# A gated cross-attention and expert block on one core: gates by broadcast DMA, three accumulator banks per half, and clipping shared with ScalarE

## The chip, the cores and the metric

One core of one Trainium2 chip runs the whole block. The metric is the device time of one execution in microseconds (us); the median of three runs is 292.56 us before the change (291.83 to 294.69).

## The reference

There are 16 batches of 128 tokens of width 128. First comes masked 16-head cross attention (head width 8), added to x with a tanh gate; then a layer norm, an RMS norm, a router and an expert feed-forward stage, added with a second tanh gate. The change lies in the expert stage:

```python
logits = xn @ wg + bg                                   # 2048 tokens, 16 experts
vals, idx = jax.lax.top_k(logits, 4)
gates = jax.nn.softmax(vals, axis=-1)                   # gate_full: zero for experts not chosen
h = jnp.einsum('th,ehd->etd', xn, w1) + b1[:, None, :]  # every expert for every token
a = jnp.minimum(h[..., ::2], 7.0)
b = jnp.clip(h[..., 1::2], -7.0, 7.0)
s = a * jax.nn.sigmoid(1.702 * a) * (b + 1.0)
y = jnp.einsum('eti,eih->eth', s, w2) + b2[:, None, :]
t = jnp.einsum('eth,te->th', y, gate_full)
```

## The kernel before, in words

Each engine has its own hand-written instruction stream; semaphores order them. The attention stage (`step`, one call for each batch and three more to drain) takes about the first 137 us. Its last steps also rank the router's logits (`largest_gates`, `softmax_gates`, first for batches 0 to 11, then for 12 to 15), turn the gates into 32 rows of a table `gT` by transposes (`gates_T` L898, `evacuate_gates` L665), and split the first four experts' weights into two f16 parts (`expert_hi` L412 on ScalarE, `expert_lo` L313 on GpSimd and L631 on VectorE).

The expert stage has 4 groups of 4 batches (512 tokens), and 16 experts in each group, 64 steps k = 16n + e in all. In one step:

- TensorE, `up` L964: three f16 matmuls for the gated half into bank `p_ha` (banks 0 and 1 in turn), three for the linear half into `p_hb` (banks 2 and 3); `spread_gate` L974: one matmul of a selector with `gT`, which puts expert e's gate of every token on all 128 partitions, in `p_g` (banks 4 and 5); `down` L985, three steps behind (LAG = 3): three matmuls that add into `p_y` (bank 6). `product` L958 issues each three, so L960 to L962 stand for the up and the down matmuls alike.
- ScalarE, `group` L499: `silu` L507 from `p_ha` to SBUF, then `hidden_hi` L489 of the step before, which rounds `hid` to f16 (`hidh` L493).
- VectorE, `group` L790: a clip from below of the linear half with its bias, in place in PSUM (L794); `gated` = min(silu, cap) × gate (L798); `hid` = min(linear, cap) × gated (L803).
- GpSimd: `hidl` = hid − hidh (L357).

The order on each engine is that of its loop: VectorE clips step k, then multiplies it, then clips step k + 1. TensorE may write `p_ha` of step k when silu of step k − 2 is done, and `p_hb` when `hid` of step k − 2 is done (L970). Once per group there are two matmuls for the second bias (L996, L997, at e = 3), four transposes of the finished group (`tokens_out` L999, at e = 5), an evacuation on ScalarE (`collect` L495, at e = 3) and the output's scale and residual on VectorE (`finish` L785, after e = 6). In the first group, up to e = 11, each engine also splits the weights of expert e + 4. SyncE's queue loads everything before the expert stage, then waits for each finished group and stores it (L267).

Of the kernel before, what the change touches and what calls it, by code (L numbers as in the profile page):

```python
# [42 lines left out]
EARLY_EXPERTS = 4  # L43
EARLY_BATCHES = B - GROUP


def flamingo_block(nc, x, ctx_mem, seq_len, g_xattn, g_ffn, key_bias, norm_scale, wg, bg, w1, b1, w2, b2, out):
# [4 lines left out]
    with ExitStack() as stack:  # L52
# [54 lines left out]
        b1b = sb("b1b", [I, E])  # L107
        b2r = sb("b2r", [2 * E, D])
# [37 lines left out]
        hid = ring("hid", [I, N])  # L146
# [17 lines left out]
        GATE_TILES = ((0, 8, bank[4][:, :].bitcast(F16)), (8, 4, bank[5][:, :].bitcast(F16)), (12, 4, bank[7][:, :].bitcast(F16)))  # L164
        p_b1 = bank[7][:, 0:2 * E]

        p_ha, p_hb, p_g, p_y, p_out = bank[0:2], bank[2:4], bank[4:6], bank[6], bank[7]
# [27 lines left out]

        block = stack.enter_context(nc.Block())

# [44 lines left out]
        @block.sync  # L242
        def _(sp):
            def load(b, par):
                sp.dma_start(call[:, at(b, 2 * D)],
                             ctx_rows[:, bass.ds(b, 1), :].rearrange("p b d -> p (b d)")).then_inc(ctx_in[par], 16)
                sp.dma_start(xall[:, at(b)], x_rows[:, bass.ds(b, 1), :].rearrange("p b d -> p (b d)")).then_inc(x_in[par], 16)

            for b in range(2):
                load(b, b)  # L250
            for dst, src, s in ((ns[:, :], norm_scale.rearrange("(s o) -> s o", o=1), ns_in),
                                (b1r[:, :], b1, b1_in),
                                (b2r[0:E, :], b2, b2_in),
                                (b2r[E:2 * E, :], b2, b2_in),
                                (wgs[:, :], wg, wg_in),
                                (bgs[:, :], bg.rearrange("(o n) -> o n", o=1).broadcast_to([S, E]), bg_in)):
# [10 lines left out]
            for n in range(G):  # L267
# [7 lines left out]
        def _(pool):  # L275
# [76 lines left out]
            def group(n, first):  # L352
                for e in range(E):

                    k = E * n + e
                    pool.wait_ge(hidh_ready, k + 1)
                    nc.gpsimd.tensor_tensor(hidl[e % HID_SLOTS][:, :], hid[e % 2][:, :], hidh[e % HID_SLOTS][:, :],  # L357
                                            ALU.subtract).then_inc(hidl_ready, 1)
                    if first and e + EARLY_EXPERTS < E:
                        expert_lo(e + EARLY_EXPERTS)  # L360
# [5 lines left out]
        def _(act):  # L366
# [68 lines left out]

            def exponentials(part):
# [18 lines left out]
            def step(b, half, par, exists):  # L455
# [22 lines left out]
                if at_step(b, B + 2):  # L478
                    for e in range(EARLY_EXPERTS // 2, EARLY_EXPERTS):
# [8 lines left out]
            def hidden_hi(n, e):  # L488
# [4 lines left out]
                nc.scalar.activation(hidh[e % HID_SLOTS][:, :], hid[e % 2][:, :], ACT.Copy).then_inc(hidh_ready, 1)  # L493
# [5 lines left out]
            def group(n, first):  # L499
                for e in range(E):  # L500
# [4 lines left out]
                    if not early(k, 2):  # L505
                        act.wait_ge(gated_ready, k - 1)
                    nc.scalar.activation(silu[e % 2][:, :], p_ha[e % 2][:, :], ACT.Silu, bias=b1a[:, e:e + 1],  # L507
                                         scale=ALPHA / W_SCALE).then_inc(silu_ready, 1)
# [11 lines left out]
            act.wait_ge(b1_ready, 1)  # L520
            run_groups(act, group, tail)
# [3 lines left out]
        def _(dve):  # L525
# [200 lines left out]
            nc.vector.tensor_scalar(b1b[:, :], p_b1[:, E:2 * E], 1.0, W_SCALE, ALU.add, ALU.mult).then_inc(b1_ready, 1)  # L726
            dve.wait_ge(bg_in, 16)
# [62 lines left out]
            def group(n, first):  # L790
                for e in range(E):
                    par, k = e % 2, E * n + e
                    dve.wait_ge(hb_done, k + 1)
                    nc.vector.tensor_scalar(p_hb[par][:, :], p_hb[par][:, :], b1b[:, e:e + 1], W_SCALE * (1.0 - LIMIT),  # L794
                                            ALU.add, ALU.max).then_inc(lin_ready, 1)
                    dve.wait_ge(silu_ready, k + 1)
                    dve.wait_ge(g_done, k + 1)
                    nc.vector.scalar_tensor_tensor(gated[par][:, :], silu[par][:, :], SILU_CAP, p_g[par][:, :],  # L798
                                                   ALU.min, ALU.mult).then_inc(gated_ready, 1)
                    dve.wait_ge(gated_ready, k + 1)  # L800
                    if not early(k, 2):
                        dve.wait_ge(hidl_ready, k - 1)
                    nc.vector.scalar_tensor_tensor(hid[par][:, :], p_hb[par][:, :], W_SCALE * (1.0 + LIMIT), gated[par][:, :],  # L803
                                                   ALU.min, ALU.mult).then_inc(hid_ready, 1)
# [12 lines left out]
        def _(pe):  # L817
# [146 lines left out]
            def up(n, e):  # L964
                par, k = e % 2, E * n + e
                if early(k, E):
                    pe.wait_ge(w1lo_ready, k + 1)
                for j, (dst, free, done) in enumerate(((p_ha, silu_ready, ha_done), (p_hb, hid_ready, hb_done))):
                    if not early(k, 2):
                        pe.wait_ge(free, k - 1)  # L970
                    w = slice((2 * e + j) * I, (2 * e + j + 1) * I)
                    product(dst[par][:, :], w1h[:, w], w1l[:, w], xh[:, at(n, N)], xl[:, at(n, N)], True, True).then_inc(done, 1)

            def spread_gate(n, e):  # L974
# [5 lines left out]
                if not early(k, 2):  # L980
                    pe.wait_ge(gT_ready, 2 if early(k, E) else 3)
# [3 lines left out]
            def down(n, e):  # L985
# [8 lines left out]
                if e == 0:  # L994

                    nc.tensor.matmul(p_y[:, :], b2h[:, :], gT[0:2 * E, at(n, N)], start=False, stop=False)  # L996
# [56 lines left out]
```

## Time and profile before

| what | value |
|---|---|
| median of three runs | 292.56 us (291.83 to 294.69) |
| the profiled execution's own time | 291.93 us |
| its span, first to last instruction | 290.1 us |
| TensorE busy | 243.2 us, 84% |
| VectorE busy | 247.5 us, 85% |
| ScalarE busy | 186.5 us, 64% |
| GpSimd busy | 136.7 us, 47% |
| mean granted TensorE clock | 0.872 of full speed |

Busy times are summed over the span. A row of the timeline gives the start and the duration of one instruction, in us from the span's start; on one engine the next instruction can start a little before the duration of the one in front has ended, so the cost of an instruction in a row of work is the distance from start to start.

### The profile page before, as it was taken

Reading aid. Unit: us, or ns where it says so; the run is one execution under the profiler, and the core shown is the slowest. Engines: PE = TensorE matmul, PEld = TensorE weight load, DVE = VectorE, ACT = ScalarE, POOL = GpSimd, SP = SyncE. Lnnn points to the kernel's source line nnn. Section 1 sums busy time; section 2 is a strip of 40 time slices with the busy share of each in tenths; the row PEclk is TensorE's granted clock in tenths of the full one; section 3 lists DMA queues with packets and bytes.
Section 4 is the critical chain, followed back from the end, with each engine's and each line's share of the span. In section 5 each row is a group of like instructions: output and inputs, shape, how many; then the busy total and the mean of one; then the engine's idle time right before and its main releaser. Section 6 shows DMA issues by size and latency. Waiting matters only on the chain.

```text
span 290.1 us, 5882 instructions
## 1 busy us (share of the span) xinstructions
PE 243.2 (84%) x1978; PEld 131.1 (45%) x1978; DVE 247.5 (85%) x648; ACT 186.5 (64%) x378; POOL 136.7 (47%) x188
## 2 busy tenths in 40 slices
PE   0558778878889897856699999999999999999992
PEld 0345455555556664534234344444444444444430
DVE  5867888999998887486999999899998999989981
ACT  3457777888887876536889866556564565645551
POOL 2941333444443332236277775545554455444641
PEclk9999777777775757555999999999999999999998
DMA  3558700000000000000000000010000100001001
GB/s 74 171 144 260 232 1 2 3 3 0 2 3 2 1 2 0 2 1 0 0 2 1 1 2 1 0 38 0 1 0 3 36 0 0 2 0 37 2 0 36
DMA packets 10445, 7.77 MB, mean 27 GB/s; under 512 B 1664, under 2 KB 9904, under 8 KB 10416
## 3 DMA queue, kind: packets, MB, share of 16 engines
q1 hardware_dynamic: 9840, 7.39, 8.9%
q8 instruction: 16, 0.26, 0.4%
q14 instruction: 13, 0.11, 0.1%
q10 hardware_dynamic: 576, 0.01, 0.1%
HBM read 6.35 MB, written 1.05 MB: 26 GB/s over the span
## 4 chain that ended last, share of the span: by engine, by line
PE 60%; DVE 26%; issue 7%; POOL 4%; DMA 1%; ACT 1%; POOLq 0%; DVEq 0%
PE bank L960 11%; PE bank L962 11%; PE bank L961 11%; PE bank L874 6%; PE bank L827 4%; PE bank L838 4%; DVE bank L576 4%; PE bank L983 4%; DVE bank L794 3%; DVE gated L798 3%; PE bank L848 3%; DVE q2T L624 2%; PE bank L883 2%; DVE x1s L603 2%; DVE bank L595 2%
## 5 line engine op out<-in xcount | busy, mean ns | idle before, releaser
L357 POOL TENSOR_TENSOR hidl<-hid,hidh 128x512 f16<-128x512 f32 x64 | 74.1, 1158 | 65.7 <-ACT hidh L493 65.7
L507 ACT ACTIVATE silu<-bank,b1a 128x512 f32<-128x512 f32 x64 | 43.7, 683 | 40.3 <-PE bank L962 40.0
L794 DVE TENSOR_SCALAR bank<-bank,b1b 128x512 f32<-128x512 f32 x64 | 48.3, 754 | 6.0 <-PE bank L962 3.7
L960 PE MATMUL bank<-xh,w1h 128*128 128x512 f16 x128 | 49.0, 383 | 3.0 <-DVE hid L803 2.4
L402 ACT ACTIVATE prob<-bank 128x512 f32<-128x512 f32 x64 | 38.0, 594 | 17.7 <-PE bank L859 17.4
L961 PE MATMUL bank<-xh,w1l 128*128 128x512 f16 x128 | 48.8, 381 | 0.0
L962 PE MATMUL bank<-xl,w1h 128*128 128x512 f16 x128 | 48.8, 381 | 0.0
L493 ACT ACTIVATE hidh<-hid 128x512 f16<-128x512 f32 x64 | 40.2, 629 | 12.1 <-DVE hid L803 11.3
L576 DVE TENSOR_REDUCE bank<-bank 128x4 f32<-128x512 f32 x64 | 44.0, 693 | 3.3 <-PE bank L838 3.1
L803 DVE SCALAR_TENSOR_TENSOR hid<-bank,gated 128x512 f32<-128x512 f32 x64 | 44.3, 692 | 2.2
L798 DVE SCALAR_TENSOR_TENSOR gated<-silu,bank 128x512 f32<-128x512 f32 x64 | 43.3, 676 | 0.0
L838 PE MATMUL bank<-kqT 27*128 27x128 f16 x256 | 24.7, 257 | 9.4 <-DVE bank L576 8.3
L291 POOL TENSOR_TENSOR rs<-v,neg_half 128x2 f32<-128x2 f32 x16 | 11.2, 698 | 42.8 <-DVE v L619 42.8
L859 PE MATMUL bank<-q2T,kqT 29*128 29x128 f16 x256 | 26.2, 258 | 4.9 <-DVE q2T L624 4.9
L874 PE MATMUL bank<-prob,vst 128*32 128x128 f32 x512 | 28.9, 364 | 0.5 <-issue 0.4
L960 PE MATMUL bank<-hidh,w2h 128*128 128x512 f16 x64 | 24.3, 379 | 1.7 <-POOL hidl L357 1.7
L983 PE MATMUL bank<-gT,sel 128*128 128x512 f16 x64 | 24.3, 379 | 0.0
L961 PE MATMUL bank<-hidh,w2l 128*128 128x512 f16 x64 | 24.3, 379 | 0.0
L962 PE MATMUL bank<-hidl,w2h 128*128 128x512 f16 x64 | 24.3, 379 | 0.0
L286 POOL TENSOR_TENSOR rs<-rs,neg_half 128x1 f32<-128x1 f32 x16 | 8.8, 549 | 32.7 <-DVE rs L547 32.6
L838 PEld LDWEIGHTS bank<-kqT 27*128 27x128 f16 x256 | 14.5, 108 | 20.0 <-DVE bank L576 17.5
L960 PEld LDWEIGHTS bank<-xh,w1h 128*128 128x128 f16 x128 | 12.7, 99 | 22.5 <-DVE hid L803 6.6
(120 smaller groups left out, 408.7 us busy)
## 6 DMA issues: line engine op xcount, KB each, us to landing
call<-in_ctx_dram SPq DMA_DIRECT2D x16, 128.0 KB, 2.1
w1f<-in_L_ffn_w_dram SPq DMA_DIRECT2D x1, 2048.0 KB, 9.2
xall<-in_x_dram SPq DMA_DIRECT2D x16, 64.0 KB, 2.1
out_dram<-outb SPq DMA_DIRECT2D x4, 256.0 KB, 2.6
b2r<-in_L_ffn_b_dram SPq DMA_DIRECT2D x2, 8.0 KB, 3.0
len_i<-in_itok_Bx_dram ACTq DMA_DIRECT2D x1, 8.0 KB, 3.1
kb<-in_L_xattn_b_dram ACTq DMA_DIRECT2D x1, 0.5 KB, 3.2
gx<-in_g_xattn_dram ACTq DMA_DIRECT2D x1, 0.5 KB, 4.0
```

The lines of the kernel that those rows point to most:

```text
L357: nc.gpsimd.tensor_tensor(hidl[e % HID_SLOTS][:, :], hid[e % 2][:, :], hidh[e % HID_SLOTS][:, :], ALU.subtract).then_inc(hidl_ready, 1)
L493: nc.scalar.activation(hidh[e % HID_SLOTS][:, :], hid[e % 2][:, :], ACT.Copy).then_inc(hidh_ready, 1)
L507: nc.scalar.activation(silu[e % 2][:, :], p_ha[e % 2][:, :], ACT.Silu, bias=b1a[:, e:e + 1], scale=ALPHA / W_SCALE).then_inc(silu_ready, 1)
L576: nc.vector.tensor_reduce(p_mx[:, max_row(i):H:NB], p_max[i % 2][:, :].rearrange("p (j s) -> p j s", s=S), AX_X, ALU.max).then_inc(max_rea ...
L794: nc.vector.tensor_scalar(p_hb[par][:, :], p_hb[par][:, :], b1b[:, e:e + 1], W_SCALE * (1.0 - LIMIT), ALU.add, ALU.max).then_inc(lin_ready, 1)
L798: nc.vector.scalar_tensor_tensor(gated[par][:, :], silu[par][:, :], SILU_CAP, p_g[par][:, :], ALU.min, ALU.mult).then_inc(gated_ready, 1)
L803: nc.vector.scalar_tensor_tensor(hid[par][:, :], p_hb[par][:, :], W_SCALE * (1.0 + LIMIT), gated[par][:, :], ALU.min, ALU.mult).then_inc(h ...
L838: last = nc.tensor.matmul(p_max[i % 2][:, j * S:(j + 1) * S], kqT[par][r, 1, j, :], kqT[par][r, 0, j, :], start=True, stop=True)
L874: last = nc.tensor.matmul(p_pv[ROWS * j:ROWS * (j + 1), a, :], window, prob[par][:, i, j, :], start=k == 0, stop=k == 1)
L960: nc.tensor.matmul(dst, wh, ah, start=start, stop=False)
L961: nc.tensor.matmul(dst, wl, ah, start=False, stop=False)
L962: return nc.tensor.matmul(dst, wh, al, start=False, stop=stop)
```

## The change

`gates_T` also transposes the f32 gates to expert rows; ScalarE copies these to SBUF, SyncE stores them in a DRAM tensor laid out (expert, batch, token), and from step 8 on loads each step's 2 KB row to all 128 partitions, into eight slots of the SBUF tile `call`, which attention no longer needs. The matmul `spread_gate` stays for steps 0 to 7. Banks 4 and 5 then become the third bank of each half, and `hid` gets a third buffer; silu is written back to `p_ha`. In the experts 1, 4, 6, 9, 12 and 14 of groups 1 to 3 ScalarE clips the linear half from both sides by two Relu passes over `p_hb` in place of VectorE's instruction. The diff, cut:

```diff
+GATES_BY_PE = 8
+GATE_SLOTS = 8
+RING = 3
+CLIPS_BY_ACT = (1, 4, 6, 9, 12, 14)
...
+        def p_ha(k):
+            return bank[k % 2] if k < GATES_BY_PE else bank[(0, 1, 4)[(k - GATES_BY_PE) % RING]]
+        def p_hb(k):
+            return bank[2 + k % 2] if k < GATES_BY_PE else bank[(2, 3, 5)[(k - GATES_BY_PE) % RING]]
+        def last_user(k):
+            return k - 2 if k < GATES_BY_PE + 2 else k - RING
+        def gate_slot(k):
+            slot = k % GATE_SLOTS
+            return slot, call[:, at(slot, N)], k // GATE_SLOTS - GATES_BY_PE // GATE_SLOTS
...
+            def store_gates(first, count, row, column):
+                for b in range(count):
+                    rows = slice(row + b * E, row + (b + 1) * E)
+                    sp.dma_start(gates_dram[:, first + b, :], gate_rows[rows, at(column, S)]).then_inc(gates_stored, 16)
+            def load_gate(k):
+                n, e = k // E, k % E
+                slot, tile, turn = gate_slot(k)
+                if turn > 0:
+                    sp.wait_ge(gated_ready, k - GATE_SLOTS + 1)
+                source = gates_dram[e:e + 1, n * GROUP:(n + 1) * GROUP, :].rearrange("o b s -> o (b s)")
+                sp.dma_start(tile, source.broadcast_to([I, N])).then_inc(gate_in[slot], 16)
...
+            sp.wait_ge(gate_rows_ready, 1)
+            store_gates(0, 8, 0, 0)
+            store_gates(8, 4, 0, 1)
+            sp.wait_ge(gates_stored, 16 * EARLY_BATCHES)
+            sp.wait_ge(k_ready, B)
+            sp.wait_ge(v_ready, B)
+            for k in range(GATES_BY_PE, E * G):
+                if k == E:
+                    sp.wait_ge(gate_rows_ready, 2)
+                    store_gates(12, 4, 0, 2)
+                if k == E * (G - 1):
+                    sp.wait_ge(gates_stored, 16 * B)
+                load_gate(k)
+                if k >= 2 * E and k % E == E - 1:
+                    store_out(k // E - 2)
+            for n in (G - 2, G - 1):
+                store_out(n)
...
+            def gate_rows_out(part):
+                act.wait_ge(gT_done, part + 2)
+                if part == 0:
+                    nc.scalar.activation(gate_rows[0:GROUP * E, S:2 * S], p_gate_rows[1], ACT.Copy)
+                    nc.scalar.activation(gate_rows[:, 0:S], p_gate_rows[0], ACT.Copy).then_inc(gate_rows_ready, 1)
...
                 if at_step(b, B + 2):
+                    gate_rows_out(0)
                     for e in range(EARLY_EXPERTS // 2, EARLY_EXPERTS):
                         expert_hi(e)
...
+            def clip_top(n, e):
+                k = E * n + e
+                act.wait_ge(hb_done, k + 1)
+                nc.scalar.activation(p_hb(k)[:, :], p_hb(k)[:, :], ACT.Relu, bias=b1top[:, e:e + 1],
+                                     scale=-1.0).then_inc(clip_step, 1)
+            def clip_bottom(n, e):
+                act.wait_ge(clip_step, len(CLIPS_BY_ACT) * (n - 1) + CLIPS_BY_ACT.index(e) + 1)
+                nc.scalar.activation(p_hb(E * n + e)[:, :], p_hb(E * n + e)[:, :], ACT.Relu, bias=span[:, 0:1],
+                                     scale=-1.0).then_inc(lin_ready, 1)
...
+                    nc.scalar.activation(target[:, :], p_ha(k)[:, :], ACT.Silu, bias=b1a[:, e:e + 1],
                                          scale=ALPHA / W_SCALE).then_inc(silu_ready, 1)
+                    if clipped_by_act(n, e):
+                        clip_top(n, e)
                     if e >= 1:
                         hidden_hi(n, e - 1)
                     elif not first:
                         hidden_hi(n - 1, E - 1)
+                    if clipped_by_act(n, e):
+                        clip_bottom(n, e)
+                    if first and e == LAST_GATES + 2:
+                        gate_rows_out(1)
...
+                if m == 1:
+                    dve.wait_ge(gate_rows_ready, 1)
                 nc.vector.tensor_copy(gT[0:2 * E, n * S:(n + count) * S], p[0:2 * E, 0:count * S]).then_inc(gT_ready, 1)
...
+            dve.wait_ge(b1_ready, 1)
+            nc.vector.memset(span[:, :], 2.0 * W_SCALE * LIMIT)
+            nc.vector.tensor_scalar(b1top[:, :], b1b[:, :], -1.0, W_SCALE * (1.0 + LIMIT), ALU.mult, ALU.add).then_inc(b1top_ready, 1)
...
+                    if not clipped_by_act(n, e):
+                        dve.wait_ge(hb_done, k + 1)
+                        nc.vector.tensor_scalar(p_hb(k)[:, :], p_hb(k)[:, :], b1b[:, e:e + 1], W_SCALE * (1.0 - LIMIT),
+                                                ALU.add, ALU.max).then_inc(lin_ready, 1)
                     dve.wait_ge(silu_ready, k + 1)
...
+                        slot, gates, turn = gate_slot(k)
+                        dve.wait_ge(gate_in[slot], 16 * (turn + 1))
+                        nc.vector.scalar_tensor_tensor(gated[par][:, :], p_ha(k)[:, :], SILU_CAP, gates,
+                                                       ALU.min, ALU.mult).then_inc(gated_ready, 1)
                     dve.wait_ge(gated_ready, k + 1)
+                    if not early(k, RING):
+                        dve.wait_ge(hidl_ready, k - RING + 1)
+                    if clipped_by_act(n, e):
+                        dve.wait_ge(lin_ready, k + 1)
+                        nc.vector.scalar_tensor_tensor(hid[k % RING][:, :], p_hb(k)[:, :], W_SCALE * (1.0 - LIMIT),
+                                                       gated[par][:, :], ALU.add, ALU.mult).then_inc(hid_ready, 1)
...
+                if m > 0:
+                    last = nc.tensor.transpose(p_gate_rows[m][:, :], gate[:, n:n + count, :].rearrange("p b e -> p (b e)"), idf[:, :])
+                if m == 1:
+                    last = nc.tensor.transpose(p_gate_rows[0][:, :], gate[:, 0:8, :].rearrange("p b e -> p (b e)"), idf[:, :])
...
+                ha_free = silu_ready if k < GATES_BY_PE else gated_ready
+                for j, (dst, free, done) in enumerate(((p_ha(k), ha_free, ha_done), (p_hb(k), hid_ready, hb_done))):
+                    if last_user(k) >= 0:
+                        pe.wait_ge(free, last_user(k) + 1)
...
-                    spread_gate(n, e)
+                    if E * n + e < GATES_BY_PE:
+                        spread_gate(n, e)
```

## Rows read from the trace of the kernel before

**Rows 1.** The page's part 4: the chain that ended last, by engine.

```profile
PE 60%; DVE 26%; issue 7%; POOL 4%; DMA 1%; ACT 1%; POOLq 0%; DVEq 0%
```

**Rows 2.** Windows, 220 to 240 us: length, busy us of each engine, clock, DMA share, GB/s.

```profile
220.00:240.00 20.00, 20.00 (x96) 9.33 (x95) 18.29 (x28) 11.40 (x19) 10.28 (x9) 1.00 0.05 14
```

**Rows 3.** Timeline, one step late in the last group: start, duration, engine, instruction.

```profile
274.59 0.38 PE L960 MATMUL bank<-xh,w1h 128*128 128x512 f16 x1
...
275.89 0.38 PE L983 MATMUL bank<-gT,sel 128*128 128x512 f16 x1
...
276.75 0.38 PE L960 MATMUL bank<-xh,w1h 128*128 128x512 f16 x1
...
277.47 0.69 DVE L803 SCALAR_TENSOR_TENSOR hid<-bank,gated 128x512 f32<-128x512 f32 x1
277.60 0.69 ACT L507 ACTIVATE silu<-bank,b1a 128x512 f32<-128x512 f32 x1 [0.94 <-PE bank L962]
...
278.19 0.63 ACT L493 ACTIVATE hidh<-hid 128x512 f16<-128x512 f32 x1
278.25 0.76 DVE L794 TENSOR_SCALAR bank<-bank,b1b 128x512 f32<-128x512 f32 x1
...
278.90 1.16 POOL L357 TENSOR_TENSOR hidl<-hid,hidh 128x512 f16<-128x512 f32 x1 [1.00 <-ACT hidh L493]
```

**Rows 4.** Timeline of VectorE: steps 8, 12, 13, 15 and the last step.

```profile
159.79 0.67 DVE L798 SCALAR_TENSOR_TENSOR gated<-silu,bank 128x512 f32<-128x512 f32 x1
...
169.81 0.69 DVE L803 SCALAR_TENSOR_TENSOR hid<-bank,gated 128x512 f32<-128x512 f32 x1
170.42 0.75 DVE L794 TENSOR_SCALAR bank<-bank,b1b 128x512 f32<-128x512 f32 x1
...
175.75 0.69 DVE L803 SCALAR_TENSOR_TENSOR hid<-bank,gated 128x512 f32<-128x512 f32 x1
...
281.78 0.69 DVE L803 SCALAR_TENSOR_TENSOR hid<-bank,gated 128x512 f32<-128x512 f32 x1
```

**Rows 5.** Timeline of TensorE around the second bias and around the group's transposes.

```profile
218.26 0.38 PE L962 MATMUL bank<-hidl,w2h 128*128 128x512 f16 x1
...
219.11 0.39 PE L960 MATMUL bank<-xh,w1h 128*128 128x512 f16 x1
...
222.57 0.38 PE L983 MATMUL bank<-gT,sel 128*128 128x512 f16 x1
...
223.22 0.38 PE L960 MATMUL bank<-hidh,w2h 128*128 128x512 f16 x1
```

**Rows 6.** Groups of instructions: busy us, mean ns of one, idle before.

```profile
L787 DVE SCALAR_TENSOR_TENSOR outb<-bank,out_scale,res 128x512 f32<-128x512 f32 x4 | 3.0, 744 | 4.2 <-PE bank L1005 4.2
```

**Rows 7.** Timeline of ScalarE in the first group: two instructions with no wait between.

```profile
142.25 0.63 ACT L493 ACTIVATE hidh<-hid 128x512 f16<-128x512 f32 x1 [1.00 <-DVE hid L803]
...
142.79 0.42 ACT L418 ACTIVATE w1h<-w1f 128x256 f16<-128x256 f32 x1
```

**Rows 8.** DMA issues: times issued, KB each, us from issue to landing.

```profile
w1f<-in_L_ffn_w_dram SPq DMA_DIRECT2D x1, 2048.0 KB, 9.2
...
out_dram<-outb SPq DMA_DIRECT2D x4, 256.0 KB, 2.6
```

**Rows 9.** Timeline, the set-up on VectorE and the passage from attention to experts.

```profile
17.62 0.15 DVE L726 TENSOR_SCALAR b1b<-bank 128x16 f32<-128x16 f32 x1
...
126.44 0.69 PE L883 MATMUL bank<-idf,pvs 128*128 128x128 f32 x2 [0.50 <-ACT pvs L410]
...
134.49 0.42 ACT L418 ACTIVATE w1h<-w1f 128x256 f16<-128x256 f32 x1
...
135.24 0.61 PE L896 MATMUL bank<-wgs,xnT 128*128 128x16 f32 x2
...
135.97 0.31 ACT L419 ACTIVATE w2h<-w2f 128x128 f16<-128x128 f32 x1
...
137.59 0.26 ACT L439 ACTIVATE expo<-below 128x64 f32<-128x64 f32 x1 [1.31 <-DVE below L646]
```

More of the change, by code:

```diff
@@ L107, in flamingo_block @@
         b1b = sb("b1b", [I, E])
+        b1top = sb("b1top", [I, E])
+        span = sb("span", [I, 1])
+        gate_rows = sb("gate_rows", [D, 3 * S])
         b2r = sb("b2r", [2 * E, D])
@@ L145, in flamingo_block @@
         gated = ring("gated", [I, N])
-        hid = ring("hid", [I, N])
+        hid = ring("hid", [I, N], F32, RING)
         hidh = ring("hidh", [I, N], F16, HID_SLOTS)
@@ L164, in flamingo_block @@
         GATE_TILES = ((0, 8, bank[4][:, :].bitcast(F16)), (8, 4, bank[5][:, :].bitcast(F16)), (12, 4, bank[7][:, :].bitcast(F16)))
+        p_gate_rows = (bank[5][:, N // 2:N // 2 + S], bank[5][0:GROUP * E, N // 2 + S:N], bank[7][0:GROUP * E, N // 2:N // 2 + S])
         p_b1 = bank[7][:, 0:2 * E]
-        p_ha, p_hb, p_g, p_y, p_out = bank[0:2], bank[2:4], bank[4:6], bank[6], bank[7]
+        p_g, p_y, p_out = bank[4:6], bank[6], bank[7]
+        gates_dram = nc.dram_tensor("gates_dram", (E, B, S), F32, kind="Internal").ap()
         x_in, ctx_in = sems("x_in0 x_in1"), sems("ctx_in0 ctx_in1")
@@ L194, in flamingo_block, with clipped_by_act @@
         ysb_ready, oT_done, outb_ready, stored = sems("ysb_ready oT_done outb_ready stored")
+        gate_rows_ready, gates_stored, b1top_ready, clip_step = sems("gate_rows_ready gates_stored b1top_ready clip_step")
+        gate_in = [sem(f"gate_in{slot}") for slot in range(GATE_SLOTS)]
         block = stack.enter_context(nc.Block())
+        def p_ha(k):
[7 more added lines that the diff above has]
+            return slot, call[:, at(slot, N)], k // GATE_SLOTS - GATES_BY_PE // GATE_SLOTS
+        def clipped_by_act(n, e):
+            return n > 0 and e in CLIPS_BY_ACT
         def at(t, w=D):
@@ L265, in _, with store_out @@
             sp.dma_start(w2f[:, :].rearrange("p (e n) -> p e n", e=E), w2.rearrange("e h n -> h e n")).then_inc(w2_in, 16)
-            for n in range(G):
+            def store_gates(first, count, row, column):
[9 more added lines that the diff above has]
+                sp.dma_start(tile, source.broadcast_to([I, N])).then_inc(gate_in[slot], 16)
+            def store_out(n):
                 sp.wait_ge(outb_ready, n + 1)
@@ L356, in group @@
                     pool.wait_ge(hidh_ready, k + 1)
-                    nc.gpsimd.tensor_tensor(hidl[e % HID_SLOTS][:, :], hid[e % 2][:, :], hidh[e % HID_SLOTS][:, :],
+                    nc.gpsimd.tensor_tensor(hidl[e % HID_SLOTS][:, :], hid[k % RING][:, :], hidh[e % HID_SLOTS][:, :],
                                             ALU.subtract).then_inc(hidl_ready, 1)
@@ L434, in residual @@
                                      bias=rescale[par][:, 1:2]).then_inc(res_ready, 1)
+            def gate_rows_out(part):
[3 more added lines that the diff above has]
+                    nc.scalar.activation(gate_rows[:, 0:S], p_gate_rows[0], ACT.Copy).then_inc(gate_rows_ready, 1)
+                else:
+                    act.wait_ge(gT_ready, 3)
+                    nc.scalar.activation(gate_rows[0:GROUP * E, 2 * S:3 * S], p_gate_rows[2], ACT.Copy).then_inc(gate_rows_ready, 1)
             def exponentials(part):
@@ L492, in hidden_hi @@
                     act.wait_ge(down_done, k + 1 - HID_SLOTS)
-                nc.scalar.activation(hidh[e % HID_SLOTS][:, :], hid[e % 2][:, :], ACT.Copy).then_inc(hidh_ready, 1)
+                nc.scalar.activation(hidh[e % HID_SLOTS][:, :], hid[k % RING][:, :], ACT.Copy).then_inc(hidh_ready, 1)
+            def clip_top(n, e):
[7 more added lines that the diff above has]
+                                     scale=-1.0).then_inc(lin_ready, 1)
             def collect(n):
@@ L504, in group @@
                     act.wait_ge(ha_done, k + 1)
-                    if not early(k, 2):
-                        act.wait_ge(gated_ready, k - 1)
-                    nc.scalar.activation(silu[e % 2][:, :], p_ha[e % 2][:, :], ACT.Silu, bias=b1a[:, e:e + 1],
+                    if k < GATES_BY_PE:
+                        if not early(k, 2):
+                            act.wait_ge(gated_ready, k - 1)
+                        target = silu[e % 2]
+                    else:
+                        target = p_ha(k)
+                    nc.scalar.activation(target[:, :], p_ha(k)[:, :], ACT.Silu, bias=b1a[:, e:e + 1],
                                          scale=ALPHA / W_SCALE).then_inc(silu_ready, 1)
+                    if clipped_by_act(n, e):
+                        clip_top(n, e)
                     if e >= 1:
@@ L520, in _ @@
             act.wait_ge(b1_ready, 1)
+            act.wait_ge(b1top_ready, 1)
             run_groups(act, group, tail)
@@ L796, in group @@
                     dve.wait_ge(silu_ready, k + 1)
-                    dve.wait_ge(g_done, k + 1)
-                    nc.vector.scalar_tensor_tensor(gated[par][:, :], silu[par][:, :], SILU_CAP, p_g[par][:, :],
-                                                   ALU.min, ALU.mult).then_inc(gated_ready, 1)
-                    dve.wait_ge(gated_ready, k + 1)
[L801 to L804, printed above, removed]
+                    if k < GATES_BY_PE:
+                        dve.wait_ge(g_done, k + 1)
+                        nc.vector.scalar_tensor_tensor(gated[par][:, :], silu[par][:, :], SILU_CAP, p_g[par][:, :],
+                                                       ALU.min, ALU.mult).then_inc(gated_ready, 1)
+                    else:
+                        slot, gates, turn = gate_slot(k)
+                        dve.wait_ge(gate_in[slot], 16 * (turn + 1))
+                        nc.vector.scalar_tensor_tensor(gated[par][:, :], p_ha(k)[:, :], SILU_CAP, gates,
+                                                       ALU.min, ALU.mult).then_inc(gated_ready, 1)
@@ new lines, in group @@
+                    dve.wait_ge(gated_ready, k + 1)
+                    if not early(k, RING):
[4 more added lines that the diff above has]
+                                                       gated[par][:, :], ALU.add, ALU.mult).then_inc(hid_ready, 1)
+                    else:
+                        nc.vector.scalar_tensor_tensor(hid[k % RING][:, :], p_hb(k)[:, :], W_SCALE * (1.0 + LIMIT),
+                                                       gated[par][:, :], ALU.min, ALU.mult).then_inc(hid_ready, 1)
@@ L994, in down @@
                 if e == 0:
+                    if n == G - 1:
+                        pe.wait_ge(gT_ready, 3)
                     nc.tensor.matmul(p_y[:, :], b2h[:, :], gT[0:2 * E, at(n, N)], start=False, stop=False)
```

11 lines of the change are left out of this document (2 added, 9 removed).

## The prediction

> **What bounds the kernel now.** I read four views, from the coarse to the fine. The chain that ended last gives TensorE 60% of the span and VectorE 26%, with nearly no DMA and 1% of ScalarE [rows 1]: two engines take turns as the bound, so the question is where. The windows answer for the expert stage: between 220 and 240 us TensorE is busy for 20.00 of 20 us at a granted clock of 1.00 (the upper level, 2.4 GHz), VectorE for 18.29, ScalarE for only 11.40 [rows 2]. The timeline shows how the two engines stand to each other. One step of TensorE is ten matmuls of 512 columns in 276.75 − 274.59 = 2.16 us, so 0.216 us each from start to start. VectorE's clip at 278.25 starts 0.09 us after hid has ended at 278.16, where two instructions that wait for nobody overlap by 0.08 (170.42 against 170.50, [rows 4]): it waits for TensorE [rows 3]. One step of VectorE, where it waits for nobody, is three instructions in (175.75 − 169.81) / 3 = 1.98 us [rows 4]. So TensorE sets the pace at 2.16 us and VectorE's floor lies only 0.18 us under it. Whatever is taken from TensorE counts only until VectorE is the bound.
>
> The stretch on which the sum is made runs from the start of hid in step 15, 175.75, to its start in the last step, 281.78 [rows 4]: 106.0 us for 48 steps, groups 1 to 3. A check: 160 matmuls × 0.216 = 34.6 us for a group, and two insertions, the second bias with 0.85 − 0.216 = 0.63 and the transposes with 0.65 − 0.216 = 0.43 [rows 5], make 35.6 us, times three 106.9; VectorE enters the stretch behind TensorE and makes up the rest.
>
> **The matmul that goes.** In steps 16 to 63 a step has nine matmuls. TensorE then needs 144 × 0.216 + 1.06 = 32.2 us for a group, 96.5 for three. The third banks cost no instruction; they let TensorE stand a step further ahead, and the second-bias insertion no longer reaches VectorE at once.
>
> **What is late next: VectorE.** An unclipped step stays clip, gated, hid: 1.98 us. gated now reads a PSUM tile and an SBUF tile as hid does, so it may take hid's 0.69 in place of 0.67 [rows 4]; I take 1.99.
>
> **The six clipped steps.** The diff takes one instruction from VectorE, 0.66 us from start to start, and one might book 6 × 0.66 us for a group. I book nothing, for the order on ScalarE is silu(k), first Relu(k), hidh(k − 1), second Relu(k). hid(k) waits for the second Relu, that stands behind hidh(k − 1), and that waits for hid(k − 1). So from hid to hid there is a loop over two engines: hid to hidh 278.19 − 277.47 = 0.72 [rows 3], hidh to the next instruction 142.79 − 142.25 = 0.54 [rows 7], the second Relu for its full length, and about 0.03 to the next engine, as between hid's end at 278.16 and hidh [rows 3]. The trace has no Relu in place in PSUM. Its nearest row is silu, also 128x512 from PSUM with a bias by partition, 0.69 [rows 3]; the bounds are hidh's 0.63 below and VectorE's own in-place clip, 0.76, above [rows 3]. With 0.69 the loop takes 1.98 us: as much as an unclipped step. VectorE idles in it for some 0.6 us where its clip used to be. ScalarE's load is no limit: with 0.60 from start to start for silu and Relu (0.69 less the 0.09 by which hidh overlaps its follower), 16 × (0.60 + 0.54) + 12 × 0.60 + 0.6 for its evacuation = 26 us of a group.
>
> **The sum for a group.** 10 × 1.99 + 6 × 1.98 + finish, 0.744 [rows 6] less the usual 0.08 of overlap = 32.4 us, just over TensorE's 32.2. Three groups take 97.3 us in place of 106.0: −8.7 us.
>
> **The first group** keeps its pace. From step 8 TensorE loses its matmul there too, but VectorE is at its floor already (steps 12 to 15 at 1.98) and has the weight splits on top. No gain.
>
> **The passage into the expert stage** gets longer. TensorE's twelve gate transposes end at 135.24, when the router's matmul starts. Two f32 transposes of 128 columns are added; two took 0.69 at 126.44 [rows 9], so the router's result, for which VectorE waits ahead of gT, comes about 0.7 later. ScalarE started on experts 2 and 3 at 134.49 and ended at 136.28; now it first waits until about 135.95, makes two copies (0.5 together), and does the same 1.8 us of splits until 138.3, so the exponential of 137.59 comes at about 138.3: +0.7 too. The two run beside each other, and VectorE needs both: +0.7, once. The two new set-up instructions on VectorE stand at 17.6, just ahead of work that TensorE waits for; like L726 with 0.15 each, and a wait for the engine's own result: +0.3. These could cost 0.3 to 1.5 together; I take 1.0.
>
> **The DMAs.** SyncE waits for the gate rows, issues 12 small stores, waits for them and then issues loads of 256 KB. Nothing else is in that queue but the output stores, which now wait behind loads; the last load goes out seven steps before the last step, so the last store waits for its group alone and the tail stays. The first gate from DRAM is wanted at 159.79 [rows 4], over 20 us after the rows are there. After that one load per step is wanted, with seven steps of lead. The 2 MB load of w1 landed in 9.2 us [rows 8], so 1.15 us for 256 KB, against a step of 1.99. I cost them at nothing; the cover is those seven steps.
>
> **Total.** 291.93 − 8.7 + 1.0 = 284.2 us. That starts from the profiled execution, 0.6 us under the median of the three runs, which is the scatter between runs; I add nothing for it.
>
> **Rivals.**
>
> *TensorE stays the bound.* If the second Relu takes 0.63 or less, or VectorE gains from a clip after all, 96.5 us are left for three groups: 291.93 − 9.5 + 1.0 = 283.4. For it: the two floors differ by 0.2 us for a group. Against it: nothing lets VectorE run ahead over hid(k). Shorter than this it cannot get without shorter matmuls.
>
> *The first Relu blocks ScalarE (slower than before).* It waits for the linear half, and hidh(k − 1) is behind it. Where that half arrives only when hid(k − 1) has ended, as before the change (clip at 278.25, hidh at 278.19 [rows 3]), hidh is late by a whole Relu, 0.6 us from start to start: 18 × 0.6 = 10.8 us, so 295.0. It decides from 7.7 / 18 = 0.43 us per clipped step on. For it: the floors are nearly equal, so TensorE's lead is thin. Against it: VectorE is the slower one by my sum, a third bank holds the lead, and the lead is there at the start, since steps 12 to 15 ran at 1.98 without a wait. The Trainium skill (ScalarE: Activation LUTs, Rules for kernel authors) wants relu, max and min on VectorE and not on ScalarE. By that rule the clips are a loss, of the size of this rival; the rows of both engines here, 0.76 against 0.69, don't show ScalarE as the slower one.
>
> *The loads set the pace.* All 128 partitions read the same 2 KB. No row shows such a read. If a load holds the DMA engines for as long as a 256 KB store takes to land, 2.6 us [rows 8], 48 steps take 124.8: 311.7. It decides from 2.19 us per load on. Against it: w1's pace of 1.15. The Trainium skill (DMA: Bandwidth & Descriptors, Latency and other measured facts) gives 103 GB/s where the partitions' streams lie at an unlucky power of two from each other in HBM, with lock-stepped streams on one channel as the supposed reason. An estimate by that figure is 2.5 us per load and 309 us; a pitch of zero is not the case it measured, and no row here tells.
>
> **How the numbers follow.** My forecast, 0.70: 284.2, with its own range 282.5 to 287 (the Relu's bounds, 18 × 0.07 upward, a lost overlap of 0.09 on ScalarE, 1.6, and the passage). TensorE as the bound, 0.12: 283.4. The blocked ScalarE, 0.10: anywhere from 287 to 295. The loads, 0.08: 290 and up. A run of this kernel tells about 1% from no change, so the lines are at 289.6 and 295.5. Faster: 0.70 + 0.12 + 0.04 of the third = 0.86. The same: 0.05 of the third and 0.01 of the fourth. Slower: 0.01 and 0.07. The range 281.5 to 289.5 leaves out most of the last two.
>
> **What would show it.** Right: from group 1 on hid starts about every 1.98 us in clipped and unclipped steps alike; in a clipped step VectorE idles about 0.6 us with ScalarE's second Relu as releaser; TensorE shows small waits for the first time; groups are 32.4 us apart; gate loads land in under 10 us and no gated waits for one; the first clip is about 0.7 us later against the start of the stage. Wrong: hidh starting more than 0.1 us after hid in clipped steps, VectorE waiting on a DMA, a Relu far from 0.69, or a group near 30 us, which would mean that the loop through ScalarE isn't there.

## The result and the profile after

The changed kernel takes 289.13 us (median of 4 runs, 288.7 to 291.11) against 292.47 us (the kernel before, with a fourth run), a ratio of 0.988 with a 95% interval of 0.984 to 0.992. It is faster by 3.3 us, 1.2%, where 8.3 us were forecast: the gain is clear of the scatter, but small. The profiled execution took 288.78 us with a span of 287.0, 3.1 less than before.

The chain of work that ended last, in the profile of the changed kernel, answers to [rows 1]: VectorE now leads it, and GpSimd and ScalarE have their share.

```profile
DVE 39%; PE 31%; issue 11%; POOL 9%; ACT 7%; DMA 1%; POOLq 0%; DVEq 0%
```

The windows answer to [rows 2]. From 180 to 200 us, where the group changes, TensorE idles for 1.24 us; from 220 to 240 it is as full as before. There ScalarE works 15.9 us of 20 in place of 11.4, VectorE 16.3 in place of 18.3, and the DMA engines move 138 GB/s, with an output store among the loads.

```profile
180.00:200.00 20.00, 18.76 (x89) 8.36 (x87) 16.13 (x25) 15.78 (x27) 10.76 (x10) 1.00 0.42 127
...
220.00:240.00 20.00, 20.00 (x97) 9.28 (x95) 16.34 (x26) 15.85 (x28) 11.10 (x10) 1.00 0.50 138
```

The timeline of step 17, a clipped one, answers to [rows 3]. From hid to hid, 178.55 to 180.59, it takes 2.04 us: 0.73 to hidh, 0.53 to the second Relu (L583), its 0.64, and 0.14 to hid. VectorE idles 0.75 us, where some 0.6 were forecast, with that Relu as the releaser.

```profile
178.55 0.69 DVE L922 SCALAR_TENSOR_TENSOR hid<-bank,gated 128x512 f32<-128x512 f32 x1
...
179.28 0.63 ACT L571 ACTIVATE hidh<-hid 128x512 f16<-128x512 f32 x1 [0.22 <-DVE hid L922]
...
179.81 0.64 ACT L583 ACTIVATE bank<-bank,span 128x512 f32<-128x512 f32 x1
...
180.59 0.69 DVE L919 SCALAR_TENSOR_TENSOR hid<-bank,gated 128x512 f32<-128x512 f32 x1 [0.75 <-ACT bank L583]
```

Three steps later comes what the forecast did not have. This timeline runs from step 18 to step 20.

```profile
181.31 0.63 ACT L571 ACTIVATE hidh<-hid 128x512 f16<-128x512 f32 x1 [0.28 <-DVE hid L919]
...
181.85 0.58 ACT L588 ACTIVATE ysb<-bank 128x512 f32<-128x512 f32 x1
...
182.57 0.38 PE L1083 MATMUL bank<-hidh,w2h 128*128 128x512 f16 x1 [1.24 <-ACT ysb L588]
...
184.55 0.69 DVE L922 SCALAR_TENSOR_TENSOR hid<-bank,gated 128x512 f32<-128x512 f32 x1
184.71 0.66 ACT L602 ACTIVATE bank<-bank,b1a 128x512 f32<-128x512 f32 x1 [0.78 <-PE bank L1085]
...
185.35 0.66 ACT L577 ACTIVATE bank<-bank,b1top 128x512 f32<-128x512 f32 x1
...
185.94 0.62 ACT L571 ACTIVATE hidh<-hid 128x512 f16<-128x512 f32 x1
...
187.24 0.69 DVE L919 SCALAR_TENSOR_TENSOR hid<-bank,gated 128x512 f32<-128x512 f32 x1 [1.15 <-ACT bank L583]
```

Read it from the third line. TensorE is ahead, and wants to start the new group's sum in `p_y`; it waits 1.24 us until ScalarE has evacuated the old one (`collect`, ysb). ScalarE does that late because it stands behind hidh of step 17, which waits for VectorE. After the wait, and the second bias behind it, TensorE's lead (the products that it has ready before the other engines want them) is gone: silu of step 20 (L602, 184.71) waits 0.78 us for TensorE. The first Relu (L577) follows at 185.35, and hidh of step 19 comes at 185.94, 0.70 us after its hid had ended at 185.24. So hid of step 20 starts 2.69 us after hid of step 19, and the same happens with 2.34 us in step 22, behind the four transposes. All three groups show these two steps, alike to 0.01 us.

From hid of step 15, at 176.57, to hid of step 63, at 277.53, the 48 steps take 100.96 us, 106.0 before [rows 4]. Of what is left of the gain, some goes in the tail. The timeline of TensorE's last products:

```profile
276.15 0.39 PE L1083 MATMUL bank<-hidh,w2h 128*128 128x512 f16 x1 [1.08 <-POOL hidl L424]
...
278.19 0.61 PE L1083 MATMUL bank<-hidh,w2h 128*128 128x512 f16 x1 [1.22 <-POOL hidl L424]
...
280.17 0.61 PE L1083 MATMUL bank<-hidh,w2h 128*128 128x512 f16 x1 [0.52 <-POOL hidl L424]
280.57 0.63 PE L1084 MATMUL bank<-hidh,w2l 128*128 128x512 f16 x1
281.00 0.63 PE L1085 MATMUL bank<-hidl,w2h 128*128 128x512 f16 x1
...
282.32 1.11 PE L1130 MATMUL bank<-idf,ysb 128*128 128x128 f32 x4 [0.69 <-ACT ysb L588]
```

From 278.19 on, these matmuls last 0.61 to 0.63 us and start 0.40 to 0.43 apart, in place of 0.38 and 0.22. The window from 278 to 283 us has a granted clock of 0.51, the lower level (1.2 GHz). From the last hid, 277.53, to the span's end it takes 9.44 us, and 8.32 before (from 281.78 [rows 4]).

```profile
278.00:283.00 5.00, 3.60 (x9) 1.25 (x10) 0.22 (x1) 1.23 (x2) 1.29 (x2) 0.51 0.00 0
```

The passage into the stage has the two waits that were worked out, against [rows 9]: the two new transposes push the router's matmul to 136.01, ScalarE waits 1.32 us for them (at 136.26), and the exponential comes at 138.39. Their price is smaller than the 0.7 us forecast. From the start of the twelve gate transposes to that exponential it took 3.74 us before, and takes 4.20 now: +0.46. The start before the change, and the rows after it:

```profile
133.85 1.46 PE L902 MATMUL bank<-idh,gst 128*32 128x128 f16 x12
```

```profile
134.19 1.46 PE L1021 MATMUL bank<-idh,gst 128*32 128x128 f16 x12
...
135.80 0.42 PE L1025 MATMUL bank<-idf,gate 128*128 128x128 f32 x1
136.01 0.45 PE L1015 MATMUL bank<-wgs,xnT 128*128 128x16 f32 x2
136.26 0.27 ACT L507 ACTIVATE gate_rows<-bank 64x128 f32<-64x128 f32 x1 [1.32 <-PE bank L1025]
...
138.39 0.26 ACT L516 ACTIVATE expo<-below 128x64 f32<-128x64 f32 x1
142.33 0.69 DVE L922 SCALAR_TENSOR_TENSOR hid<-bank,gated 128x512 f32<-128x512 f32 x1
```

The first hid is 0.80 us later than before (141.53). Beside the 0.46 us, the set-up instructions on VectorE hold up its next reduction from 17.70 to 17.90, +0.20; with these two, 0.14 us is left, which can't be told from the scatter of the attention stage (last section). The gate loads land in 3.3 us by the median, and nobody waits for one; the first eight, issued close together, took 4.0 to 10.9 us, three of them more than the 10 us of the forecast. This row answers to [rows 8].

```profile
call<-gates_dram SPq DMA_DIRECT2D x56, 256.0 KB, 3.3
```

So the span adds up: +0.82 up to hid of step 15, 100.96 − 106.03 = −5.07 in the 48 steps, +1.12 in the tail, −3.1 together.

### The profile page after: what moved, and what is told of

Its sections match the earlier page's. It is cut to its first block, busy times and chain, and to the rows that moved or that the text cites. A ratio compares the mean times of both kernels' runs of the same rounds, so it can differ in the third digit from the quotient of the medians.

```text
span 287.0 us, 5755 instructions
## 1 busy us (share of the span) xinstructions
PE 238.6 (83%) x1925; PEld 127.1 (44%) x1925; DVE 233.1 (81%) x632; ACT 205.6 (72%) x417; POOL 137.0 (48%) x188
## 4 chain that ended last, share of the span: by engine, by line
DVE 39%; PE 31%; issue 11%; POOL 9%; ACT 7%; DMA 1%; POOLq 0%; DVEq 0%
DVE bank L902 7%; PE bank L993 7%; POOL hidl L424 6%; PE bank L957 5%; DVE gated L912 4%; PE bank L946 4%; DVE hid L922 4%; DVE bank L678 3%; ACT hidh L571 3%; PE bank L967 3%; PE bank L1083 2%; DVE q2T L726 2%; DVE hid L919 2%; PE bank L1002 2%; ACT bank L583 2%
## 5 line engine op out<-in xcount | busy, mean ns | idle before, releaser
L424 POOL TENSOR_TENSOR hidl<-hid,hidh 128x512 f16<-128x512 f32 x64 | 74.1, 1158 | 59.3 <-ACT hidh L571 59.3
L602 ACT ACTIVATE bank<-bank,b1a 128x512 f32<-128x512 f32 x56 | 36.4, 650 | 3.6 <-PE bank L1085 3.6
L912 DVE SCALAR_TENSOR_TENSOR gated<-bank,call 128x512 f32<-128x512 f32 x56 | 38.1, 681 | 0.5 <-ACT bank L602 0.5
L902 DVE TENSOR_SCALAR bank<-bank,b1b 128x512 f32<-128x512 f32 x46 | 34.5, 750 | 0.0
L957 PE MATMUL bank<-kqT 27*128 27x128 f16 x256 | 26.4, 273 | 7.6 <-DVE bank L678 6.5
L978 PE MATMUL bank<-q2T,kqT 29*128 29x128 f16 x256 | 27.9, 274 | 4.3 <-DVE q2T L726 4.3
L993 PE MATMUL bank<-prob,vst 128*32 128x128 f32 x512 | 30.0, 375 | 0.2 <-issue 0.2
L957 PEld LDWEIGHTS bank<-kqT 27*128 27x128 f16 x256 | 15.5, 114 | 18.9 <-DVE bank L678 14.8
```

Of the source, the lines that this page charges most:

```text
L424: nc.gpsimd.tensor_tensor(hidl[e % HID_SLOTS][:, :], hid[k % RING][:, :], hidh[e % HID_SLOTS][:, :], ALU.subtract).then_inc(hidl_ready, 1)
L902: nc.vector.tensor_scalar(p_hb(k)[:, :], p_hb(k)[:, :], b1b[:, e:e + 1], W_SCALE * (1.0 - LIMIT), ALU.add, ALU.max).then_inc(lin_ready, 1)
L912: nc.vector.scalar_tensor_tensor(gated[par][:, :], p_ha(k)[:, :], SILU_CAP, gates, ALU.min, ALU.mult).then_inc(gated_ready, 1)
L957: last = nc.tensor.matmul(p_max[i % 2][:, j * S:(j + 1) * S], kqT[par][r, 1, j, :], kqT[par][r, 0, j, :], start=True, stop=True)
L993: last = nc.tensor.matmul(p_pv[ROWS * j:ROWS * (j + 1), a, :], window, prob[par][:, i, j, :], start=k == 0, stop=k == 1)
```

## The experiments

All runs stand beside runs of the kernel before on the same chip; ratios are against those. Where the total is blurred by the attention stage ahead (see the last section), I read the 48 steps from hid of step 15 to hid of step 63.

**Are the clips worth anything?** The gates by DMA and the three banks alone:

```diff
-CLIPS_BY_ACT = (1, 4, 6, 9, 12, 14)
+CLIPS_BY_ACT = ()
```

> No expert is clipped on ScalarE; VectorE clips all of them, gates still come by DMA and the banks are still three. My theory (in a clipped step the time from hid to hid is a loop through ScalarE of 2.04 us, no shorter than VectorE's own 1.98, and the first Relu holds up hidh where TensorE has lost its lead): faster than the changed kernel by about 2 us, steps of 1.98 us throughout but for steps 4, 6 and 7 of a group, steps 16 to 63 in about 98.8 us in place of 101.0. Rival (the clips are worth the 0.66 us each that they take from VectorE): slower by 2 us or more.

Measured: 286.18 us, ratio 0.978 (0.974 to 0.982), 3.0 us faster than with the clips by the medians; the 48 steps take 98.78 us. Every step takes 1.98 but step 4 (2.19), step 6 (2.34) and step 7 (2.64, with the output's scale and residual) of each group. Step 6 is as long as with the clips. The rival, which books VectorE's spared 0.66 us as a gain, falls: in this order the clips are a loss of 2.2 us in the stretch.

**Does the evacuation take the lead?** ScalarE's part of the loop, changed alone:

```diff
-                    if e == LAG and not first:
-                        collect(n - 1)
                     act.wait_ge(ha_done, k + 1)
...
                     nc.scalar.activation(target[:, :], p_ha(k)[:, :], ACT.Silu, bias=b1a[:, e:e + 1],
                                          scale=ALPHA / W_SCALE).then_inc(silu_ready, 1)
+                    if e == LAG - 1 and not first:
+                        collect(n - 1)
                     if clipped_by_act(n, e):
                         clip_top(n, e)
```

> ScalarE evacuates the finished group's sum one place earlier, after silu of step 2 and ahead of hidh of step 1, in place of ahead of silu of step 3. My theory (TensorE's wait of 1.24 us for that evacuation takes its lead, and the lead is what steps 4 and 6 lack): that wait falls under 0.4 us, steps 4 and 6 of a group come down from 2.69 and 2.34 to about 2.04, and the run is 2 to 2.9 us faster than the changed kernel. Rival (the second bias, 0.63, and the transposes, 0.43, take the lead by themselves): steps 4 and 6 stay, no change of time.

Measured: 287.23 us, ratio 0.979 (0.976 to 0.983); the 48 steps take 98.30, 2.66 less than the changed kernel. Steps 4 and 6 of every group are at 2.04 and 2.12. In the list of waits TensorE's wait for the evacuation was 3.7 us for three groups, and is now:

```profile
PE bank L1083 <- ACT ysb L588: 1.1, 3, 0.4
```

The second bias and the transposes stood where they were, so they alone don't cost steps 4 and 6.

**Both.** No clips on ScalarE and the early evacuation, with no other edit:

> No clips on ScalarE, and the early evacuation as well. My theory (VectorE's floor of 1.98 us is then the bound, and what steps 4 and 6 still lost without the clips, 0.2 and 0.36 us in each group, came from TensorE's wait of 1.18 for the evacuation): steps 16 to 63 take 97.0 to 97.4 us, 1.3 to 1.8 us less than without the clips alone. Rival (the second bias and the transposes alone cost those 0.56 us): as without the clips alone, 98.8.

Measured: the 48 steps take 97.00 us, and every step 1.98 but step 7. Its windows show two engines that are full at once, TensorE and VectorE:

```profile
200.00:220.00 20.00, 20.00 (x94) 8.48 (x93) 19.66 (x31) 12.31 (x21) 11.79 (x11) 1.00 0.42 132
```

The total is 286.34, ratio 0.976 (0.972 to 0.980), no less than without the clips alone. Between the two profiled runs the first hid is 1.62 us later, at 143.27 against 141.65, and this takes back most of the 1.78 that the stretch gained.

**Is it the order of the Relu passes?** The second Relu goes ahead of hidh:

```diff
                     if clipped_by_act(n, e):
                         clip_top(n, e)
+                        clip_bottom(n, e)
                     if e >= 1:
                         hidden_hi(n, e - 1)
                     elif not first:
                         hidden_hi(n - 1, E - 1)
-                    if clipped_by_act(n, e):
-                        clip_bottom(n, e)
```

> In a clipped step ScalarE does both Relu passes before hidh of the step before. My theory (the loop is there because the second Relu stands behind hidh): a clipped step with TensorE's lead falls from 2.04 us to between 1.35 and 1.94 us and TensorE becomes the bound with 32.2 us and its wait of 1.24 for a group; 0.5 to 1 us faster than the changed kernel. Rival (a clipped step takes 2.04 because of the length of the Relus themselves): clipped steps stay at 2.0 or get longer, since hidh is now later, and the run is the same or slower.

Measured: 284.36 us, ratio 0.969 (0.965 to 0.973); the 48 steps take 95.87. Where TensorE is ahead a clipped step takes 1.33 us, as in this timeline of step 17: hid at 179.67, both Relu passes beside it, hid at 181.00 with no wait.

```profile
179.52 0.65 ACT L577 ACTIVATE bank<-bank,b1top 128x512 f32<-128x512 f32 x1
179.67 0.69 DVE L921 SCALAR_TENSOR_TENSOR hid<-bank,gated 128x512 f32<-128x512 f32 x1
180.20 0.66 ACT L583 ACTIVATE bank<-bank,span 128x512 f32<-128x512 f32 x1
180.28 0.68 DVE L911 SCALAR_TENSOR_TENSOR gated<-bank,call 128x512 f32<-128x512 f32 x1
180.79 0.62 ACT L571 ACTIVATE hidh<-hid 128x512 f16<-128x512 f32 x1
181.00 0.69 DVE L918 SCALAR_TENSOR_TENSOR hid<-bank,gated 128x512 f32<-128x512 f32 x1
```

The loop through hidh is the cause of the 2.04, and without it TensorE is the bound: the groups take 31.6, 32.2 and 32.2 us, where its floor is 32.2, and the first is shorter by the lead with which TensorE enters. My size was too small, 5.1 us of stretch in place of 0.5 to 1: I had let the wait for the evacuation stand at 1.24 per group, but with hidh out of the Relus' way ScalarE comes to it in time, and TensorE waits for it once, 0.69 us.

**The Relu order with the early evacuation**, both edits in one kernel:

> Both Relu passes ahead of hidh, and the early evacuation. My theory (with both Relu passes in front TensorE is the bound, 32.2 us for a group, and waits for the evacuation only once, 0.69): within 0.7 us of the run with the Relu order alone. Rival (steps 4 and 6 of that run, 2.45 and 2.34, still are a loss by the late evacuation): 1.5 us or more faster.

Measured: 283.37 us, ratio 0.966 (0.961 to 0.970); the 48 steps take 95.45, 0.42 less. Steps 4 and 6 stay at 2.51 and 2.34 in groups 2 and 3, which costs nothing where TensorE is full (20.00 of 20 from 200 to 260 us). This is the lowest median of the study, but its interval overlaps that of the Relu order alone.

**The tail.** Four matmuls that nobody reads, before each of the last three down products:

```diff
+                pe.wait_ge(outb_ready, n)
                 for e in range(E - LAG, E):
+                    for _ in range(4):
+                        nc.tensor.matmul(p_out[:, :], w1h[:, 0:I], xh[:, at(n, N)], start=True, stop=True)
                     down(n, e)
```

> Before each of the last three down products TensorE runs four more matmuls into a bank that is free; they change no output. My theory (the last 1.15 us are lost because TensorE idled over 1 us three times and its granted clock fell to the lower level, so the last matmuls start every 0.43 us): from hid of the last step to the end 8.4 us in place of 9.5, last down matmuls 0.22 apart, about 1 us faster than the changed kernel. Rival (the tail is longer because of the DMA queue or of GpSimd): it stays at 9.5 us.

Measured: 287.53 us, ratio 0.982 (0.978 to 0.986). From the last hid, 277.07, to the end it takes 8.33 us, 1.11 less; the steps are those of the changed kernel (100.95 us). The last products start 0.22 apart, and the four transposes take 0.66 in place of 1.11:

```profile
279.72 0.39 PE L1083 MATMUL bank<-hidh,w2h 128*128 128x512 f16 x1 [0.30 <-POOL hidl L424]
279.95 0.38 PE L1084 MATMUL bank<-hidh,w2l 128*128 128x512 f16 x1
280.16 0.38 PE L1085 MATMUL bank<-hidl,w2h 128*128 128x512 f16 x1
281.23 0.66 PE L1130 MATMUL bank<-idf,ysb 128*128 128x128 f32 x4 [0.69 <-ACT ysb L588]
```

So the lower clock is what the tail lost. My expectation had three gaps of over 1 us as the cause; the changed kernel has two ahead of the fall, 1.08 and 1.22. That gaps decide the cost by themselves is not shown: without the clips and with the early evacuation there are three gaps of 1.16 us in the tail, and there the level falls too, but only when the last transpose has ended, at 279.3. The tail is 8.32 us.

```profile
277.00:279.30 2.30, 1.47 (x7) 0.63 (x7) 0.00 (x0) 0.60 (x1) 0.08 (x1) 1.00 0.00 0
279.35:282.00 2.65, 0.00 (x0) 0.00 (x0) 0.74 (x1) 0.00 (x0) 0.00 (x0) 0.50 0.33 99
```

**The loads.**

```diff
-                load_gate(k)
+                if k < 2 * GATES_BY_PE:
+                    load_gate(k)
...
-                        dve.wait_ge(gate_in[slot], 16 * (turn + 1))
+                        dve.wait_ge(gate_in[slot], 16)
```

> The 48 gate loads of groups 1 to 3 are left out; those groups are computed with the gates of experts 8 to 15 of group 0. My theory (the loads land in 3.3 us with seven steps of lead and cost the engines nothing): within 0.7 us of the changed kernel, hid 0.69, hidl 1.16, steps as they were. Rival (130 GB/s of writes into SBUF slow the engines or hold up VectorE): 1.5 us or more faster.

Measured: 289.70 us, ratio 0.989 (0.984 to 0.994), the 48 steps 100.93 against 100.96 with the loads. hidl, gated and hid take 1157, 680 and 691 ns there, and 1158, 681 and 692 with the loads. The 48 loads of 256 KB cost nothing. Their price on the DMA engines is still higher than forecast: while the first eight were under way these engines were busy all the time and moved 155 GB/s, so an estimate is 256 KB / 155 GB/s = 1.7 us for a load, in place of 1.15. The step of 1.98 us covers that, but not by much.

```profile
150.00:158.00 8.00, 8.00 (x41) 3.55 (x40) 7.90 (x15) 7.03 (x18) 5.85 (x8) 1.00 1.01 155
```

The instructions with the loads left out:

```profile
L425 POOL TENSOR_TENSOR hidl<-hid,hidh 128x512 f16<-128x512 f32 x64 | 74.0, 1157 | 59.4 <-ACT hidh L572 59.4
...
L913 DVE SCALAR_TENSOR_TENSOR gated<-bank,call 128x512 f32<-128x512 f32 x56 | 38.1, 680 | 0.5 <-ACT bank L603 0.5
...
L923 DVE SCALAR_TENSOR_TENSOR hid<-bank,gated 128x512 f32<-128x512 f32 x46 | 31.8, 691 | 1.6
```

**The clips alone, on the kernel before**: the two Relu passes, their constants and VectorE's branch for clipped steps; gates by matmul, two banks.

```diff
+                    if clipped_by_act(n, e):
+                        clip_top(n, e)
                     if e >= 1:
                         hidden_hi(n, e - 1)
                     elif not first:
                         hidden_hi(n - 1, E - 1)
+                    if clipped_by_act(n, e):
+                        clip_bottom(n, e)
```

> The kernel before, with the six clipped experts of groups 1 to 3 alone: gates by matmul, two banks. My theory (without a lead of TensorE the first Relu holds up hidh, so a clipped step takes 2.4 us or more, and the following steps make it up at 1.98 because TensorE is the bound): 0 to 2 us slower than the kernel before. Rival (what VectorE is spared shows): faster than the kernel before by 1 us or more.

Measured: 293.71 us, ratio 1.003 (1.000 to 1.006); the 48 steps take 106.37 us, 106.03 before. The rival's gain doesn't come. Step 20 takes 3.16 us, 185.38 to 188.54: the first Relu comes when TensorE's half is there, at 186.65, and hidh of step 19, whose hid ended at 186.07, only at 187.24. Of the 18 clipped steps 14 take 2.3 to 3.2 us; the other four, those of expert 9 and the first of expert 1, take 2.03 to 2.06. I had put down 2.4 or more for all: ten lie under that, these four and the six of experts 12 and 14 with 2.34 and 2.35.

```profile
185.38 0.69 DVE L838 SCALAR_TENSOR_TENSOR hid<-bank,gated 128x512 f32<-128x512 f32 x1
...
186.65 0.66 ACT L507 ACTIVATE bank<-bank,b1top 128x512 f32<-128x512 f32 x1
...
187.24 0.62 ACT L501 ACTIVATE hidh<-hid 128x512 f16<-128x512 f32 x1
187.76 0.65 ACT L513 ACTIVATE bank<-bank,span 128x512 f32<-128x512 f32 x1
...
188.54 0.69 DVE L835 SCALAR_TENSOR_TENSOR hid<-bank,gated 128x512 f32<-128x512 f32 x1 [0.92 <-ACT bank L513]
```

## Why the prediction missed, step by step

The direction held, and so did the loop through ScalarE; the gain was 3.3 us where 8.3 were forecast, and the sum for a group failed. By the profiled executions 288.78 − 284.2 = 4.6 us have to be found.

- **The matmul that goes**: right. TensorE's floor of 96.5 us for three groups is met by the Relu order that lets it bind, 95.87.
- **VectorE is late next**: right. Unclipped steps take 1.98; gated stayed at 0.68, so the 0.01 per step that I added for its new operand is −0.3 us.
- **The clipped steps**: the loop was right, the term mis-sized, by two errors that partly cancel. Its last hop, from ScalarE's Relu to VectorE, takes 0.13 us in all 18 steps and not the 0.03 that I carried over from the hop the other way; the Relu takes 0.65 and not 0.69. That makes 2.04 in place of 1.98, 18 × 0.055 = +1.0 us.
- **The sum for a group is the step that failed.** I set VectorE's 32.4 beside TensorE's 32.2 and took the larger, as if TensorE's lead would last. `collect` stands in my load of ScalarE as 0.6 us of work and nowhere as something that TensorE waits for. With VectorE as the bound, ScalarE's order hangs on hid, so the evacuation is late, TensorE waits 1.24 us, and steps 4 and 6 find no lead: 0.65 and 0.30 us over 2.04, 3 × 0.95 = +2.9 us. The early evacuation gives 2.66 of it back. A sign of being wrong that I had named shows there: hidh starts 0.70 us (step 20) and 0.35 us (step 22) after the hid that it reads has ended. Groups take 33.65 us and not 32.4.
- **"The tail stays"** failed: it rested on the last store alone, and +1.1 us came from TensorE's lower clock level.
- **The passage and set-up**, +1.0: the passage cost 0.46 where I had 0.7, the set-up 0.20 where I had 0.3. Up to hid of step 15 the run is 0.82 us later, so −0.2 in this sum; that it comes so close is partly luck, as 0.16 of it is scatter.
- **The DMAs at nothing**: right in time, though the price of a load was 1.7 us and not 1.15.

1.0 + 2.9 − 0.3 + 1.1 − 0.2 = 4.5, of 4.6.

Of the rivals, the blocked ScalarE was the real one, in 6 of 18 clipped steps; three of these, the steps 6, are as long without any clip. I had argued it away by a lead that is there at the start, and had not asked what would use that lead up. The loads as the pace fell: reads of one 2 KB row by all partitions ran at 155 GB/s from 150 to 158 us, without anyone waiting. The Trainium skill (DMA: Bandwidth & Descriptors, Latency and other measured facts) gives 103 GB/s for an unlucky pitch of the rows; the loads here were faster than that. The Trainium skill's rule to leave relu, max and min to VectorE (ScalarE: Activation LUTs, Rules for kernel authors) named the right side for the order that was measured, as the clips lost; but not by the price of the instruction: a Relu in place took 0.65 us, VectorE's clip 0.75, and in the other order the clips on ScalarE gain, 95.87 against 98.78.

## What to carry to other kernels

Taking an instruction off an engine frees only what the next wait in its order allows: follow the value from its last use to its next (hid, hidh, Relu, hid) before booking the time, and look first whether the order on the helping engine closes a loop. When the bound moves from one engine to another, go through everything that happens once per group and that the old bound did not wait for; the engine that was ahead meets it first, and its lead is what the other steps live on. Between two engines with floors 1% apart, the larger floor is a lower end and no forecast.

## What the runs showed of the hardware

- Silu with a bias by partition took 683 ns from PSUM to SBUF (64 instructions of the kernel before; 673 for the eight of the changed one), and 650 ns with PSUM as its target (56 instructions). The Trainium skill (PSUM — Partial Sum Buffer, Specifications) has ScalarE faster to PSUM than to SBUF; the traces agree, by 33 ns, or 23 within the changed kernel.
- TensorE's granted clock fell to its lower level near the end of every run, and what it cost hung on whether products were left. In the changed kernel it fell at 278.1 us, without the clips at 277.6, with the early evacuation at 278.8, each time with products or transposes still to come: tails of 9.44, 9.19 and 8.93 us. With no clips and the early evacuation it fell at 279.3, behind the last transpose, and with the four added matmuls at 284.4, 2.5 us behind it: 8.32 and 8.33. What sets the moment is open.
- In the attention stage a higher granted clock came with more time. These windows, 40 to 60 us, are of the changed kernel and of the version with the lowest median, whose attention code is the same; TensorE is busy 17.02 and 18.55 us at 0.74 and 1.00, and the first hid came at 142.33 and 144.34. Over the eight profiled runs of this attention code the first hid comes the later the higher the mean clock of the first 133 us is, from 141.65 at 0.74 to 144.34 at 0.92. It holds across the runs of one kernel too (with the Relu order alone: 282.05 us at a mean clock of 0.867, 285.35 at 0.995). No run here tells why; it is why the experiments are compared by their stretch.

```profile
40.00:60.00 20.00, 17.02 (x245) 11.98 (x243) 17.44 (x63) 16.12 (x36) 7.53 (x17) 0.74 0.01 2
```

```profile
40.00:60.00 20.00, 18.55 (x233) 12.69 (x227) 17.16 (x62) 15.64 (x35) 7.04 (x16) 1.00 0.01 2
```
